# Table split ahead of the logits, column sums between two mixes, late copies one slot earlier: a router-and-LoRA kernel on one core

## The chip, the cores and the metric

One core of one Trainium2 chip runs the whole program. The metric is device time in microseconds (us) of one execution. Five engines work side by side: TensorE (PE; its weight loads are listed as PEld), VectorE (DVE), ScalarE (ACT), GpSimd (POOL) and SyncE (SP), which here only issues transfers.

## What is computed

```python
# cond: x is (128, 32, 512), cond_128 is (128, 128)
h = gelu(cond_128 @ W0 + b0); h = gelu(h @ W1 + b1)
att = softmax(h @ W2 + b2)                      # (128, 8)
agg_w = einsum('bk,koi->boi', att, weight)      # a 32x32 mix for each of 128 rows
agg_b = att @ bias_k                            # (128, 32)
c = einsum('boi,bih->boh', agg_w, x) + agg_b[:, :, None]
# ffn with 8 experts of rank 16
base = c @ W_base.T + b_base
w = sparsemax(c @ W_router.T + b_router)
e = einsum('bser,bse,ero->bso', einsum('bsd,edr->bser', c, lora_A), w, lora_B)
out = x + base + e
```

## The kernel before, in words

The 4,096 tokens of x are 32 tiles of 128 rows (4 samples of 32 channels each). For a tile, TensorE mixes the channels with the block-diagonal matrix `mixm[:, t]` and gives the transposed result y in PSUM (`mix(t)`, 4 chunks). y is split into a high and a low part in float32r (`hi_y` on ScalarE, `lo_y` on VectorE), and `project(t)` multiplies it with `proj`, which holds W_base, lora_A and W_router side by side in two halves of 324 columns and is split in the same way (24 matmuls, three products for each of 4 chunks and 2 halves). VectorE turns the router's columns into sparsemax weights and scales the LoRA columns with them to g (`route`), g is transposed (for most tiles by a DMA that ScalarE issues), split, and multiplied with lora_B (`lora_out`) onto the same PSUM banks. GpSimd adds to x the constant row b_base and `ab_row`, the bias of the mix times the column sums of proj (`residual`); VectorE adds the PSUM result (`finish`) and SyncE stores the tile.

The mix's bias agg_b reaches the output through those **column sums**: `ones` times the sum over the four chunks of proj. GpSimd adds the chunks up as they arrive (L281 chunks 0 and 1, L285 chunk 2, L289 chunk 3 in two halves), TensorE sums over the partitions with a matmul of ones (L611, two halves, into banks 2 and 3, which are also tile 1's output banks), VectorE copies the small columns out (`csum_small`, L473) and ScalarE the base columns (`csum_base`, L383). `project(1)` waits for both copies, as its banks are theirs; GpSimd's router bias (L296 to L301) waits for `csum_small`.

The head of the program, up to the first `project`, is a chain through all engines. Loads are issued by SyncE in the order conditioning, proj chunk 0, `wk` (the mix table), chunk 1, constants, chunks 2 and 3, x tiles. TensorE makes two hidden layers and the logits; in the gaps it runs `first_tile(c, h)`, chunk c and half h of tile 0's product with proj taken without the mix (the result v0 is mixed afterwards, L655). VectorE adds the logits' bias and takes the maximum (L433, L435), splits the table into signed terms (`wk_signed` L438, `wk_terms` L440), and after ScalarE's exponential (L369) finishes the softmax (L443 to L450). TensorE transposes att (L593), and `aggregate` (L597) multiplies it with the table: 8 matmuls for the mix matrices and one for the bias. ScalarE (L355) and VectorE (L460) copy 8 small blocks each into `mixm` for tiles 0 to 7 (`EARLY`). Then TensorE runs `mix(1)`, v0's mix (L655), `mix(2)`, `project(1)`.

The mix matrices of tiles 8 to 31 are first copied as a whole to `agg_late` (L392, L531), then laid out by `late_mix`, two blocks on each of ScalarE and VectorE in slots t = 2 to 5 of their loops; `mix(8)`, issued at the end of `project(6)`, waits for them. A slot t of those two loops runs while TensorE works on tile t + 1. `lb_lo` (L534), the low part of lora_B, is made by VectorE in slot 1; `lora_out(0)`, inside `project(2)`, waits for it.

Each engine works through its own instructions in the order written. The last two tiles are cut up so that four column pieces are added and stored at the end: the middle of tile 31 from SyncE (L248), its two outer quarters from ScalarE's queue (L417, L418), and tile 30 in two halves, one from SyncE (L250) and one from ScalarE's queue (L420).

Of the kernel before, what the change touches and what calls it, by code (L numbers as in the profile page):

```python
# [8 lines left out]
ALU = mybir.AluOpType  # L9
# [10 lines left out]
def adaln_ffn_program(nc: bass.Bass, x, cond, wk, proj, b_row, lora_b, consts, out):  # L20
    TOK, D = x.shape
    TILES = TOK // P
    C = D // P
# [29 lines left out]
    with ctx:  # L53
# [160 lines left out]
        @block.sync  # L214
        def _(sp):
            def load(t):
                sp.dma_start(xs[:, t, :], x_t[t]).then_inc(x_in[t], 16)

            def store(t):
                sp.wait_ge(out_done, t + 1)  # L220
                sp.dma_start(out_t[t], xs[:, t, :]).then_inc(stored, 16)

            w = proj.shape[1] // C

            def load_proj(c):
                sp.dma_start(proj_raw[:, c, :], proj[:, c * w:(c + 1) * w]).then_inc(proj_in[c], 16)

            sp.dma_start(cond_sb[:, :], cond).then_inc(cond_in, 16)
            load_proj(0)
            sp.dma_start(wk_raw[:, :], wk).then_inc(wk_in, 16)  # L230
            load_proj(1)
            sp.dma_start(const_sb[:, :], consts).then_inc(const_in, 16)
            load_proj(2)
            load_proj(3)
            load(1)
            load(2)
            sp.dma_start(lb_raw[:, :], lora_b).then_inc(lb_in, 16)
            load(0)
            sp.dma_start(b_base[:, :], b_row.broadcast_to([P, D])).then_inc(b_row_in, 16)
            for t in range(3, AHEAD):  # L240
                load(t)
            for t in range(LAST - 1):
                if t + AHEAD < TILES:
                    load(t + AHEAD)
                store(t)
            xs_last = xs[:, LAST:TILES + 1, :].rearrange("p t d -> p (t d)")
            sp.wait_ge(mid_done, 1)
            sp.dma_start(mid(out_t[LAST]), mid(xs_last)).then_inc(stored, 16)  # L248
            sp.wait_ge(half_done, 1)
            sp.dma_start(out_t[LAST - 1][:, 0:BH], xs[:, LAST - 1, 0:BH]).then_inc(stored, 16)  # L250
            sp.wait_ge(stored, 16 * (TILES + 3))

        @block.gpsimd
        def _(pool):
# [27 lines left out]
            for c in range(2, C - 1):  # L282
                pool.wait_ge(proj_in[c], 16)
                pool.wait_ge(proj_added, c - 1)
                nc.gpsimd.tensor_tensor(proj_sum[:, :, :], proj_sum[:, :, :], raw(c), ALU.add).then_inc(proj_added, 1)  # L285
            pool.wait_ge(proj_in[C - 1], 16)
            pool.wait_ge(proj_added, C - 2)
            for h in range(2):
                nc.gpsimd.tensor_tensor(proj_sum[:, h, :], proj_sum[:, h, :], raw(C - 1)[:, h, :], ALU.add).then_inc(proj_sum_done, 1)  # L289
# [13 lines left out]
            lo_proj(1)  # L303
            pool.wait_ge(abias_done, SPT)
# [3 lines left out]
            lo_proj(2)  # L308
# [8 lines left out]
        def _(act):  # L317
# [78 lines left out]
            for t in range(1, LAST - 1):  # L396
                hi_y(t + 2)
                if t - 1 in BY_DMA:
                    join_g(t - 1)
                if t in BY_DMA:  # L400
                    part_g(t)
                scale_csum(t + 1)
                if t not in BY_DMA:
                    hi_gT(t, ps_gT(t), t + 1)
                if 2 <= t <= 5:
                    for j, s in quadrants[2 * t - 4:2 * t - 2]:
                        cp = late_mix(nc.scalar.copy, j, s)
                    if t == 5:
                        cp.then_inc(mixm_act, 1)
# [7 lines left out]
            act.dma_start(row[:, 0, 0:QUARTER], outer(xs_last)[:, 0]).then_inc(stored, 16)  # L417
# [5 lines left out]
        def _(dve):  # L423
            def lo_proj(c):
# [6 lines left out]
            dve.wait_ge(lg_mm, 1)  # L431
            dve.wait_ge(cond_in, 16)
            nc.vector.tensor_tensor(lg[:, :], ps_lg, b2, ALU.add).then_inc(soft, 1)  # L433
            dve.wait_ge(soft, 1)
            nc.vector.tensor_reduce(nmx[:, :], lg[:, :], AX_X, ALU.max, negate=True).then_inc(soft, 1)  # L435

# [4 lines left out]
                                           ALU.mult, ALU.add).then_inc(wk_split, 1)  # L441
            dve.wait_ge(exp_done, 1)
# [29 lines left out]
            dve.wait_ge(csum_mm, 1)  # L472
            nc.vector.tensor_copy(csum_small, ps_csum_small).then_inc(csum_small_done, 1)  # L473

# [5 lines left out]
            lo_y(1)  # L480
            dve.wait_ge(ones8_set, 1)
# [38 lines left out]
            for t in range(LAST - 1):  # L520
# [11 lines left out]
                elif t == 1:  # L532
# [5 lines left out]
                elif t <= 5:  # L538
                    for j, s in quadrants[2 * t - 4:2 * t - 2]:
                        cp = late_mix(nc.vector.tensor_copy, j, s)  # L540
                    if t == 5:
# [22 lines left out]
        def _(pe):  # L564
# [25 lines left out]
            first_tile(1, 1)  # L590
            pe.wait_ge(att_done, 1)
            pe.wait_ge(const_in, 16)
            nc.tensor.transpose(ps_attT, att[:, :, :, :].bitcast(F32).rearrange("p g n k -> p (g n k)"), ident).then_inc(att_mm, 1)  # L593
            first_tile(2, 0)
# [10 lines left out]
            first_tile(2, 1)  # L605
            for h in range(2):
                first_tile(3, h)
            pe.wait_ge(ones_set, 1)
            for h in range(2):
                pe.wait_ge(proj_sum_done, h + 1)  # L610
                mm = nc.tensor.matmul(ps_csum[:, h, :], ones[:, :], proj_sum[:, h, :], start=True, stop=True)  # L611
            mm.then_inc(csum_mm, 1)

# [43 lines left out]
            mm.then_inc(proj_mm, 1)  # L657
            pe.wait_ge(abias_done, SPT)
# [112 lines left out]
```

## Time and profile before

| | |
|---|---|
| median of 3 runs | 183.14 us (182.26 to 183.59) |
| the profiled execution, whole | 183.92 us |
| its span in the profile | 182.1 us |
| TensorE busy | 175.3 us (96%) |
| VectorE, GpSimd, ScalarE busy | 110.0, 98.2, 84.2 us |
| mean granted TensorE clock | 0.989 of full speed |

The span runs from the first to the last recorded instruction; 183.92 - 182.1 = 1.8 us of the execution lie outside it. Busy shares are means over the span; the granted clock is given as a share of 2.4 GHz, so 0.50 is 1.2 GHz. In the profile's views L12 is line 12 of the code above, and in the rows "[0.44 <-DVE x L9]" after an instruction says that its engine sat idle for 0.44 us before it and that VectorE's line 9 ended that.

### The profile page before, as it was taken

The page shows a single profiled execution, that of the slowest core. Times are in us where ns is not written, and L with a number is a line of the kernel's source. Part 1 is how long each engine was busy: PE and PEld are TensorE (multiplying, and loading weights), DVE is VectorE, ACT ScalarE, POOL GpSimd, SP SyncE. Part 2 cuts the span into 40 slices and gives each one's busy share as a digit, 9 for nine tenths or more (in the row PEclk, how much of TensorE's full clock was granted, in tenths as well). Part 3 has the DMA queues.
Part 4 walks back from the last instruction along what each step waited for, and adds up shares of the span by engine and source line. Part 5 has one row for each costly group of instructions (what it writes and reads, how often), then busy time and mean ns, then how long its engine had stood idle before and what let it go on. Part 6 is the DMA issues. An engine that isn't in the chain of part 4 may idle for free.

```text
span 182.1 us, 3420 instructions
## 1 busy us (share of the span) xinstructions
PE 175.3 (96%) x1243; PEld 170.3 (94%) x1243; DVE 110.0 (60%) x386; ACT 84.2 (46%) x181; POOL 98.2 (54%) x87
## 2 busy tenths in 40 slices
PE   7799999999899999999999999999999999999992
PEld 7357999999799999999999999999999999999992
DVE  0765777876645566655555566655555666555583
ACT  3756534677455445433455445433455345433410
POOL 8594994555424555544444555544444555547560
PEclk9969999999999999999999999999999999999999
DMA  6992004344314434433343433332344334220205
GB/s 187 378 322 86 4 14 131 115 130 119 102 58 133 131 115 131 131 88 103 86 133 130 129 115 134 109 107 92 98 130 131 127 121 131 72 76 10 105 4 173
DMA packets 18704, 21.36 MB, mean 117 GB/s; under 512 B 8992, under 2 KB 9888, under 8 KB 18688
## 3 DMA queue, kind: packets, MB, share of 16 engines
q1 hardware_dynamic: 10480, 19.08, 31.5%
q10 hardware_dynamic: 8208, 2.07, 4.9%
q8 instruction: 10, 0.16, 0.5%
q14 instruction: 6, 0.05, 0.1%
HBM read 10.98 MB, written 8.39 MB: 106 GB/s over the span
## 4 chain that ended last, share of the span: by engine, by line
PE 91%; DVE 4%; ACT 2%; ACTq 1%; issue 0%; DVEq 0%; POOL 0%; POOLq 0%
PE ps_o L630 55%; PE ps_y L615 15%; PE ps_o L641 11%; PE ps_o L573 3%; PE ps_o L696 2%; PE ps_o L567 2%; DVE wk_terms L440 1%; DVE lb_lo L534 1%; ACTq L342 1%; PE ps_o L655 1%; PE ps_o L611 1%; ACT mixm L206 1%; PE ps_o L702 0%; ACT ab_row L329 0%; DVE y_lo L477 0%
## 5 line engine op out<-in xcount | busy, mean ns | idle before, releaser
L269 POOL TENSOR_TENSOR xs<-xs,ab_row 128x512 f32<-128x512 f32 x32 | 40.9, 1277 | 67.4 <-ACT ab_row L329 67.4
L630 PE MATMUL ps_o<-proj_hi,y_hi 128*128 128x324 f32 x240 | 58.0, 323 | 0.0
L630 PE MATMUL ps_o<-proj_lo,y_hi 128*128 128x324 f32 x240 | 55.1, 311 | 0.0
L630 PE MATMUL ps_o<-proj_hi,y_lo 128*128 128x324 f32 x240 | 54.9, 310 | 0.0
L517 DVE TENSOR_TENSOR xs<-ps_o,xs 128x512 f32<-128x512 f32 x30 | 20.7, 691 | 46.0 <-PE ps_o L641 46.0
L272 POOL TENSOR_TENSOR xs<-xs,b_base 128x512 f32<-128x512 f32 x32 | 41.3, 1291 | 4.9 <-POOL xs L269 0.5
L630 PEld LDWEIGHTS ps_o<-proj_lo,y_hi 128*128 128x128 f32 x240 | 40.5, 188 | 0.0
L630 PEld LDWEIGHTS ps_o<-proj_hi,y_lo 128*128 128x128 f32 x240 | 40.4, 188 | 0.0
L329 ACT ACTIVATE ab_row<-csum,abias 128x512 f32<-128x512 f32 x32 | 23.2, 724 | 34.3 <-issue 34.2
L320 ACT CAST y_hi<-ps_y 128x512 fp32r<-128x512 f32 x31 | 18.2, 587 | 44.5 <-PE ps_y L615 44.5
L630 PEld LDWEIGHTS ps_o<-proj_hi,y_hi 128*128 128x128 f32 x240 | 38.2, 189 | 0.0
L615 PE MATMUL ps_y<-mixm,xs 128*128 128x128 f32 x248 | 32.8, 275 | 0.7 <-ACT mixm L206 0.7
L615 PEld LDWEIGHTS ps_y<-mixm,xs 128*128 128x128 f32 x248 | 31.3, 191 | 1.3 <-ACT mixm L206 0.9
L477 DVE TENSOR_TENSOR y_lo<-ps_y,y_hi 128x512 fp32r<-128x512 f32 x31 | 21.4, 691 | 2.2 <-ACT y_hi L320 2.1
L641 PE MATMUL ps_o<-lb_hi,gT_hi 128*128 128x256 f32 x62 | 17.3, 279 | 0.2 <-DVE lb_lo L534 0.2
L641 PE MATMUL ps_o<-lb_lo,gT_hi 128*128 128x256 f32 x62 | 17.1, 276 | 0.0
L641 PE MATMUL ps_o<-lb_hi,gT_lo 128*128 128x256 f32 x62 | 17.1, 276 | 0.0
L347 ACT COPY gT<-gT_parts 128x256 uint16<-128x256 uint16 x27 | 13.3, 493 | 0.1
L641 PEld LDWEIGHTS ps_o<-lb_hi,gT_hi 128*128 128x128 f32 x62 | 11.6, 188 | 0.4 <-DVE lb_lo L534 0.4
L641 PEld LDWEIGHTS ps_o<-lb_hi,gT_lo 128*128 128x128 f32 x62 | 11.6, 188 | 0.0
L641 PEld LDWEIGHTS ps_o<-lb_lo,gT_hi 128*128 128x128 f32 x62 | 11.6, 188 | 0.0
L340 ACT COPY g_parts<-g 128x256 uint16<-128x256 uint16 x27 | 10.9, 402 | 0.2 <-DVE g L510 0.2
(100 smaller groups left out, 163.7 us busy)
## 6 DMA issues: line engine op xcount, KB each, us to landing
xs<-x_in_dram SPq DMA_DIRECT2D x32, 256.0 KB, 3.0
out_dram<-xs SPq DMA_DIRECT2D x30, 256.0 KB, 2.0
proj_raw<-proj_dram SPq DMA_DIRECT2D x4, 388.0 KB, 4.5
gT_parts<-g_parts ACTq DMA_TRANSPOSE x27, 2.3
lb_raw<-lora_b_dram SPq DMA_DIRECT2D x1, 256.0 KB, 5.8
b_base<-b_row_dram SPq DMA_DIRECT2D x1, 256.0 KB, 6.7
cond_sb<-cond_dram SPq DMA_DIRECT2D x1, 206.0 KB, 2.6
wk_raw<-wk_dram SPq DMA_DIRECT2D x1, 192.0 KB, 3.9
```

What stands on the lines that cost most here:

```text
L269: nc.gpsimd.tensor_tensor(xs[:, t, :], xs[:, t, :], ab_row[:, t % 2, :], ALU.add).then_inc(x_ab_done, 1)
L272: nc.gpsimd.tensor_tensor(xs[:, t, :], xs[:, t, :], b_base[:, :], ALU.add).then_inc(x_sum_done, 1)
L320: nc.scalar.copy(y_hi[:, t % 2, :, :], ps_y(t % 2)).then_inc(y_hi_done, 1)
L329: nc.scalar.activation(ab_row[:, t % 2, :].rearrange("p (h n) -> p h n", h=2), csum_base, ACT.Copy, scale=abias[:, t, :]).then_inc(ab_row_ ...
L340: nc.scalar.copy(g_parts[:, p, :, :], g[:, p, :].bitcast(U16).rearrange("p (n h) -> p h n", h=2)).then_inc(parted, 1)
L347: nc.scalar.copy(gT[:, p, :].bitcast(U16).rearrange("p (n h) -> p h n", h=2), gT_parts[:, p, :, :]).then_inc(joined, 1)
L477: nc.vector.tensor_tensor(y_lo[:, t % 2, :, :], ps_y(t % 2), y_hi[:, t % 2, :, :].bitcast(F32), ALU.subtract).then_inc(y_lo_done, 1)
L517: nc.vector.tensor_tensor(xs[:, t, :].rearrange("p (h n) -> p h n", h=2), ps_base(t), xs[:, t, :].rearrange("p (h n) -> p h n", h=2), ALU. ...
L573: mm = nc.tensor.matmul(ps_out(0)[:, h, 0:HALF], proj_raw[:, c, 2 * HALF:], proj_raw[:, c, h * HALF:(h + 1) * HALF], start=(c == 0), stop= ...
L615: return nc.tensor.matmul(ps[:, c, :], xs[:, t, c * P:(c + 1) * P], mixm[:, t, :], start=True, stop=True)
L630: mm = nc.tensor.matmul(ps_half(t, h), a[:, t % 2, c, :], b[:, c, h, :], start=(m < 2), stop=(m >= 6 * C - 2), skip_group_check=True)
L641: mm = nc.tensor.matmul(ps_base(t)[:, h], a[:, t % 2, :], b[:, h * BH:(h + 1) * BH], start=False, stop=(n == 2), skip_group_check=True)
```

## The change

- VectorE's table split (`wk_signed`, `wk_terms`) comes before the logits' bias and maximum instead of after them.
- TensorE runs `first_tile(2, 0)` before it waits for att, and `first_tile(2, 1)` between att's transpose and the aggregation.
- GpSimd adds chunk 3 to the sum in one instruction of 648 columns instead of two of 324; its `lo_proj(2)` comes before the router bias instead of after it.
- TensorE's column sums move from before `mix(1)` to between v0's mix and `mix(2)`; VectorE's `csum_small` copy moves behind `lo_y(1)`.
- `lb_lo` moves from slot 1 to slot 0 of VectorE's loop; the late copies run in slots 1 to 4 instead of 2 to 5, on both engines.
- One outer quarter of the last tile is issued by SyncE, between its middle and tile 30's half, instead of by ScalarE's queue.

```diff
--- before.py
+++ after.py
@@ -246,6 +246,9 @@
             xs_last = xs[:, LAST:TILES + 1, :].rearrange("p t d -> p (t d)")
             sp.wait_ge(mid_done, 1)
             sp.dma_start(mid(out_t[LAST]), mid(xs_last)).then_inc(stored, 16)
+            row = out_t[LAST].rearrange("p (h n) -> p h n", h=2)
+            sp.wait_ge(outer_done, 1)
+            sp.dma_start(row[:, 0, 0:QUARTER], outer(xs_last)[:, 0]).then_inc(stored, 16)
             sp.wait_ge(half_done, 1)
             sp.dma_start(out_t[LAST - 1][:, 0:BH], xs[:, LAST - 1, 0:BH]).then_inc(stored, 16)
             sp.wait_ge(stored, 16 * (TILES + 3))
@@ -279,14 +282,11 @@
             pool.wait_ge(proj_in[0], 16)
             pool.wait_ge(proj_in[1], 16)
             nc.gpsimd.tensor_tensor(proj_sum[:, :, :], raw(0), raw(1), ALU.add).then_inc(proj_added, 1)
-            for c in range(2, C - 1):
+            for c in range(2, C):
                 pool.wait_ge(proj_in[c], 16)
                 pool.wait_ge(proj_added, c - 1)
-                nc.gpsimd.tensor_tensor(proj_sum[:, :, :], proj_sum[:, :, :], raw(c), ALU.add).then_inc(proj_added, 1)
-            pool.wait_ge(proj_in[C - 1], 16)
-            pool.wait_ge(proj_added, C - 2)
-            for h in range(2):
-                nc.gpsimd.tensor_tensor(proj_sum[:, h, :], proj_sum[:, h, :], raw(C - 1)[:, h, :], ALU.add).then_inc(proj_sum_done, 1)
+                nc.gpsimd.tensor_tensor(proj_sum[:, :, :], proj_sum[:, :, :], raw(c),
+                                        ALU.add).then_inc(proj_added if c < C - 1 else proj_sum_done, 1)
 
             def router_bias(tiles, done):
 
@@ -301,11 +301,11 @@
                                         ALU.add).then_inc(zb_done, 1)
 
             lo_proj(1)
+            lo_proj(2)
             pool.wait_ge(abias_done, SPT)
             pool.wait_ge(csum_small_done, 1)
             pool.wait_ge(cond_in, 16)
             router_bias(slice(0, EARLY), 1)
-            lo_proj(2)
             lo_proj(3)
             residual(0)
             residual(1)
@@ -402,10 +402,10 @@
                 scale_csum(t + 1)
                 if t not in BY_DMA:
                     hi_gT(t, ps_gT(t), t + 1)
-                if 2 <= t <= 5:
-                    for j, s in quadrants[2 * t - 4:2 * t - 2]:
+                if t <= 4:
+                    for j, s in quadrants[2 * t - 2:2 * t]:
                         cp = late_mix(nc.scalar.copy, j, s)
-                    if t == 5:
+                    if t == 4:
                         cp.then_inc(mixm_act, 1)
             scale_csum(LAST)
             hi_gT(LAST, ps_gT_last, LAST)
@@ -414,7 +414,6 @@
             row = out_t[LAST].rearrange("p (h n) -> p h n", h=2)
             xs_last = xs[:, LAST:TILES + 1, :].rearrange("p t d -> p (t d)")
             act.wait_ge(outer_done, 1)
-            act.dma_start(row[:, 0, 0:QUARTER], outer(xs_last)[:, 0]).then_inc(stored, 16)
             act.dma_start(row[:, 1, BH - QUARTER:BH], outer(xs_last)[:, 1]).then_inc(stored, 16)
             act.wait_ge(half_done, 2)
             act.dma_start(out_t[LAST - 1][:, BH:D], xs[:, LAST - 1, BH:D]).then_inc(stored, 16)
@@ -428,17 +427,17 @@
 
             dve.wait_ge(proj_in[0], 16)
             nc.vector.tensor_copy(proj_hi[:, 0, :, :], raw(0)).then_inc(proj_hi_done[0], 1)
-            dve.wait_ge(lg_mm, 1)
+
             dve.wait_ge(cond_in, 16)
-            nc.vector.tensor_tensor(lg[:, :], ps_lg, b2, ALU.add).then_inc(soft, 1)
-            dve.wait_ge(soft, 1)
-            nc.vector.tensor_reduce(nmx[:, :], lg[:, :], AX_X, ALU.max, negate=True).then_inc(soft, 1)
-
             dve.wait_ge(wk_in, 16)
             nc.vector.tensor_scalar(wk_signed[:, :], wk_raw[:, :], sign[0:ROWS], None, ALU.mult).then_inc(wk_split, 1)
             dve.wait_ge(wk_split, 1)
             nc.vector.scalar_tensor_tensor(wk_terms[:, :], wk_raw[:, :], is_lo[0:ROWS], wk_signed[:, :].bitcast(F32),
                                            ALU.mult, ALU.add).then_inc(wk_split, 1)
+            dve.wait_ge(lg_mm, 1)
+            nc.vector.tensor_tensor(lg[:, :], ps_lg, b2, ALU.add).then_inc(soft, 1)
+            dve.wait_ge(soft, 1)
+            nc.vector.tensor_reduce(nmx[:, :], lg[:, :], AX_X, ALU.max, negate=True).then_inc(soft, 1)
             dve.wait_ge(exp_done, 1)
             nc.vector.reciprocal(rsum[:, :], esum[:, :]).then_inc(soft, 1)
             dve.wait_ge(soft, 3)
@@ -469,15 +468,14 @@
                 q = slice(CH * s, CH * s + CH)
                 nc.vector.tensor_copy(abias[q, :, 0], ps_abias[q].rearrange("p (t s) -> p s t", s=SPT)[:, s]).then_inc(abias_done, 1)
             lo_proj(0)
-            dve.wait_ge(csum_mm, 1)
-            nc.vector.tensor_copy(csum_small, ps_csum_small).then_inc(csum_small_done, 1)
-
             def lo_y(t):
                 dve.wait_ge(y_hi_done, t)
                 nc.vector.tensor_tensor(y_lo[:, t % 2, :, :], ps_y(t % 2), y_hi[:, t % 2, :, :].bitcast(F32),
                                         ALU.subtract).then_inc(y_lo_done, 1)
 
             lo_y(1)
+            dve.wait_ge(csum_mm, 1)
+            nc.vector.tensor_copy(csum_small, ps_csum_small).then_inc(csum_small_done, 1)
             dve.wait_ge(ones8_set, 1)
             dve.wait_ge(const_in, 16)
 
@@ -529,16 +527,15 @@
                 if t == 0:
                     late = slice(P // 2, P)
                     nc.vector.tensor_copy(agg_late[late], ps_agg[late, :, SPT * EARLY:]).then_inc(agg_dve, 1)
-                elif t == 1:
                     dve.wait_ge(lb_hi_done, 1)
                     nc.vector.tensor_tensor(lb_lo[:, 0:D], lb_raw[:, :], lb_hi[:, 0:D].bitcast(F32),
                                             ALU.subtract).then_inc(lb_lo_done, 1)
                     dve.wait_ge(mixm_zeroed, 2)
                     dve.wait_ge(agg_dve, 1)
-                elif t <= 5:
-                    for j, s in quadrants[2 * t - 4:2 * t - 2]:
+                elif t <= 4:
+                    for j, s in quadrants[2 * t - 2:2 * t]:
                         cp = late_mix(nc.vector.tensor_copy, j, s)
-                    if t == 5:
+                    if t == 4:
                         cp.then_inc(mixm_dve, 1)
                 if t - 1 in LATE:
                     finish(t - 1)
@@ -588,10 +585,11 @@
             first_tile(0, 1)
             first_tile(1, 0)
             first_tile(1, 1)
+            first_tile(2, 0)
             pe.wait_ge(att_done, 1)
             pe.wait_ge(const_in, 16)
             nc.tensor.transpose(ps_attT, att[:, :, :, :].bitcast(F32).rearrange("p g n k -> p (g n k)"), ident).then_inc(att_mm, 1)
-            first_tile(2, 0)
+            first_tile(2, 1)
             def aggregate(n, ps):
                 q, at = slice(n // 4 * CH, n // 4 * CH + CH), n % 4 * P
                 return nc.tensor.matmul(ps, wk_terms[q, at:at + P], attT[q, :], start=True, stop=True)
@@ -602,15 +600,8 @@
             for n in range(NG):
                 mm = aggregate(n, ps_agg[:, n, :])
             mm.then_inc(agg_mm, 1)
-            first_tile(2, 1)
             for h in range(2):
                 first_tile(3, h)
-            pe.wait_ge(ones_set, 1)
-            for h in range(2):
-                pe.wait_ge(proj_sum_done, h + 1)
-                mm = nc.tensor.matmul(ps_csum[:, h, :], ones[:, :], proj_sum[:, h, :], start=True, stop=True)
-            mm.then_inc(csum_mm, 1)
-
             def mix_chunk(t, c, ps):
                 return nc.tensor.matmul(ps[:, c, :], xs[:, t, c * P:(c + 1) * P], mixm[:, t, :], start=True, stop=True)
 
@@ -655,6 +646,11 @@
                 mm = nc.tensor.matmul(ps_half(0, h), mixm[:, 0, :], v0[:, h, :], start=True, stop=True,
                                       skip_group_check=True)
             mm.then_inc(proj_mm, 1)
+            pe.wait_ge(ones_set, 1)
+            pe.wait_ge(proj_sum_done, 1)
+            for h in range(2):
+                mm = nc.tensor.matmul(ps_csum[:, h, :], ones[:, :], proj_sum[:, h, :], start=True, stop=True)
+            mm.then_inc(csum_mm, 1)
             pe.wait_ge(abias_done, SPT)
             mix(2)
             for t in range(1, LAST - 1):
```

## Rows read from the trace of the kernel before

**Rows 1.** The page's chain that ended last: shares of the span by engine.

```profile
PE 91%; DVE 4%; ACT 2%; ACTq 1%; issue 0%; DVEq 0%; POOL 0%; POOLq 0%
```

**Rows 2.** The chain in order of time, TensorE before project(1): start, length, what.

```profile
14.45 1.09 PE ps_o L611 x4
15.54 0.89 PE ps_y L615 x8
16.43 1.09 PE ps_o L655 x4
...
18.41 1.79 PE ps_o L630 x12
```

**Rows 3.** Stretches: length, busy time of PE, PEld, DVE, ACT, POOL; clock, DMA, GB/s.

```profile
10.80:10.90 0.10, 0.10 (x5) 0.03 (x2) 0.00 (x0) 0.00 (x0) 0.10 (x1) 0.84 1.51 287
...
14.20:14.30 0.10, 0.10 (x2) 0.02 (x1) 0.10 (x1) 0.00 (x0) 0.00 (x0) 0.59 1.01 389
```

**Rows 4.** Timeline of the head: start, length, engine, line, what [idle before it].

```profile
1.65 0.42 SPq L230 DMA_DIRECT2D wk_raw<-wk_dram  x1
...
6.02 0.17 DVE L433 TENSOR_TENSOR lg<-ps_y,cond_sb 128x8 f32<-128x8 f32 x1 [0.77 <-PE ps_y L587]
6.22 0.16 DVE L435 TENSOR_REDUCE nmx<-lg 128x1 f32<-128x8 f32 x1
6.30 0.47 DVE L438 TENSOR_SCALAR wk_signed<-wk_raw,cond_sb 96x512 fp32r<-96x512 f32 x1
...
6.63 1.56 POOL L281 TENSOR_TENSOR proj_sum<-proj_raw 128x648 f32<-128x648 f32 x1 [1.89 <-DMA proj_raw<-proj_dram]
6.81 1.93 DVE L440 SCALAR_TENSOR_TENSOR wk_terms<-wk_raw,cond_sb,wk_signed 96x512 fp32r<-96x512 f32 x1
...
6.97 0.25 ACT L369 ACTIVATE ps_y<-lg,nmx 128x8 f32<-128x8 f32 x1
7.16 0.19 ACT L369 ACTIVATION_READ_ACCUMULATOR ps_y<-lg,nmx 128x1 f32 x1
...
8.67 0.15 DVE L443 RECIPROCAL rsum<-esum 128x1 f32<-128x1 f32 x1
...
9.48 0.32 PE L593 MATMUL ps_y<-const_sb,att 128*96 128x128 f32 x1 [1.58 <-DVE att L450]
...
11.00 2.27 DVE L460 COPY mixm<-ps_o 32x64 f32<-32x64 f32 x8 [0.89 <-PE ps_o L597]
```

**Rows 5.** The tile wk_raw: issue to landing of its one transfer.

```profile
DMA to landing us min/median/max: 3.9/3.9/3.9
```

**Rows 6.** Timeline: GpSimd's last sums, and what follows the column sums.

```profile
10.30 1.69 POOL L289 TENSOR_TENSOR proj_sum<-proj_sum,proj_raw 128x324 f32<-128x324 f32 x2
...
15.58 0.30 DVE L473 COPY csum<-ps_o 128x136 f32<-128x136 f32 x1 [0.56 <-PE ps_o L611]
...
16.52 0.31 POOL L300 TENSOR_TENSOR zb<-zb,cond_sb 128x64 f32<-128x64 f32 x1
...
16.95 0.59 ACT L383 COPY csum<-ps_o 128x512 f32<-128x512 f32 x1
...
17.70 0.16 DVE L494 TENSOR_TENSOR ps_o<-ps_o,zb 128x8 f32<-128x8 f32 x1
...
18.98 0.29 DVE L510 TENSOR_TENSOR g<-hb,ps_o 128x128 f32<-128x128 f32 x1
```

**Rows 7.** Timeline: TensorE's weight load of the first LoRA product.

```profile
25.84 0.19 PEld L641 LDWEIGHTS ps_o<-lb_hi,gT_hi 128*128 128x128 f32 x1 [0.44 <-DVE lb_lo L534]
```

**Rows 8.** Tile 8's mix: in the chain in order of time, then in the timeline.

```profile
48.95 1.16 PE ps_y L615 x8
...
48.95 1.16 PE L615 MATMUL ps_y<-mixm,xs 128*128 128x128 f32 x8 [0.68 <-ACT mixm L206]
```

**Rows 9.** Timeline of the end: VectorE's last additions, ScalarE's last store.

```profile
178.65 0.74 DVE L561 TENSOR_TENSOR xs<-ps_o,xs 128x256 f32<-128x256 f32 x2
...
179.64 0.44 ACTq L420 DMA_DIRECT2D out_dram<-xs  x1
```

## The prediction

> **What bounds the kernel now.** I read the chain that ended last first: 91% of the span is TensorE's own work [rows 1]. So a change is worth what it takes out of TensorE's waits, out of its slow stretches, and off the ends. Next I went through TensorE's part of the chain up to `project(1)`, the point from which tiles follow one another evenly: column sums 1.09, `mix(1)` 0.89, v0's mix 1.09, then `project(1)` from 18.41 [rows 2]. Third, the granted clock. In the slice 10.80 to 10.90 it is 0.84 on average, so it fell from full to half (2.4 to 1.2 GHz) at about 10.87; in the slice 14.20 to 14.30 it is 0.59, so it came back at about 14.28 [rows 3]. For 3.41 us TensorE worked at half speed, on work that lay on the chain: 1.71 us lost. Before the fall it had sat idle for 1.58 us, waiting for VectorE's att [rows 4].
>
> Fourth, why att was late. VectorE had the maximum at 6.38 (6.22 + 0.16) and ScalarE the exponential's sum at 7.35 (7.16 + 0.19), but the reciprocal started at 8.67: the table's second split, `wk_terms`, stood in front of it for 1.93. It began at 6.81 and ended at 8.74. GpSimd's first sum had begun at 6.63 and ended at 8.19, which is 0.55 before `wk_terms` did [rows 4]. I read this as a split that waited until the sum was over and then took 0.55. Last, I looked for TensorE's waits in the loop: 0.44 before `lora_out(0)`, for `lb_lo` [rows 7], and 0.68 before `mix(8)`, for ScalarE's late copies [rows 8].
>
> **The head, step by step.** Times are of a changed execution that starts like the profiled one. The table's transfer was issued at 1.65 and took 3.9, so it lies there at 5.55 [rows 4, 5]. `wk_signed` (0.47 [rows 4]) can run from 5.60 to 6.07 and `wk_terms` starts at 6.11, half a microsecond before GpSimd's first sum. I take 0.55 for it alone; 0.47, the other split of the same shape, and 1.93, the whole row of before, are the ends. So it ends at 6.66. Queued behind it now are the logits' bias and maximum, on which ScalarE's exponential waits: both took 0.36 (6.02 to 6.38) and end at 7.05 instead of 6.38. ScalarE started the exponential at 6.97 in any case [rows 4], so only 0.12 of that counts: exponential 7.09, its sum 0.38 later (6.97 to 7.35) at 7.47, reciprocal 7.50 instead of 8.67. From reciprocal to transpose it was 0.81 (8.67 to 9.48), from transpose to the copies into `mixm` 1.52 (9.48 to 11.00) [rows 4]. That gives the transpose at 8.31 and the copies at 9.83. `first_tile(2, 0)`, pulled ahead, fills TensorE's idle time up to the transpose, and `first_tile(2, 1)` takes the place that `first_tile(2, 0)` had behind it: both cost nothing, covered by waits for VectorE.
>
> The copies take 2.27 on VectorE [rows 4] and end at 12.10; `mix(1)` starts at 12.13. It was not these copies that held it before but TensorE's own slow work up to 15.54 [rows 2]. What TensorE has left to cover them is the two halves of chunk 3's first tile, 1.09 by the same shape in [rows 2], from 9.8 to 10.9. So a new idle time of about 1.2 us appears before `mix(1)`. Then 0.89, 1.09 and 1.09 for `mix(1)`, v0's mix and the column sums bring us to 15.20. GpSimd's sums are no hindrance: its last ended at 11.99 (10.30 + 1.69) [rows 6], and one instruction of 648 columns instead of two of 324 leaves that within 1.69 either way; it has until 14.11.
>
> Now the cost of the later column sums. `csum_small` follows 0.04 after them and takes 0.30, up to 15.54; `csum_base` (0.59 [rows 6]) follows on ScalarE up to 16.19. Both were covered before by work between the column sums and `project(1)`; the cover left is `mix(2)`, 15.20 to 16.09. So `project(1)` starts at 16.22 instead of 18.41: 2.19 less, with 0.13 of new wait in it. Behind `csum_small` also hangs tile 0's routing: the router bias was ready 0.95 after it (15.88 to 16.83), and g took 1.57 from there (17.70 to 19.27) [rows 6]. That puts g at 18.06, and TensorE wants it for the transpose after 12 matmuls, 1.79 [rows 2] after 16.22, at 18.01. With the handover I charge 0.1. `lo_proj(2)` before the router bias keeps GpSimd busy while it would only wait for `csum_small`: nothing. The head gives 2.19 - 0.1 = 2.1.
>
> All this assumes full clock. 1.71 of the 2.1 are the slow stretch that no longer comes; the rest is earlier att.
>
> In the Trainium skill, the page SBUF — State Buffer (section SBUF: two separate sides) says that VectorE instructions with two SBUF inputs and GpSimd instructions take a shared port pair whole, and that the second blocks until the first is done. Our `wk_terms` row agrees (1.93, ended 0.55 after the sum). By that rule the first sum, ready at 6.63, now waits 0.03 for `wk_terms`; without it, nothing. The time forecast is the same by both, but the rule makes a rival, below.
>
> **The loop.** `lb_lo` in slot 0 is ready well before `lora_out(0)`: the wait of 0.44 goes. What it pushes back is VectorE's `route(1)`; g of tile 1 is wanted a whole tile later, so I put nothing, and 0.44 given back as the other end. Late copies in slots 1 to 4 are done one tile earlier than now, and ScalarE's were late by 0.68; behind that wait `mix(8)` itself took 1.16 where `mix(1)` took 0.89 [rows 2, 8], another 0.27. That is 0.95. In slot 1 the copies come before `hi_y(4)` on ScalarE, whose product is wanted a tile later: nothing, at worst the same 0.95 given back as a wait elsewhere.
>
> **The end.** ScalarE's last store was issued at 179.64, after two others on its queue, while its data was ready at 179.39 (178.65 + 0.74) [rows 9]. With one fewer ahead of it, 0.2 less. SyncE takes the transfer between two of its own, and its half of tile 30 may slip by some 0.05; it was issued earlier than ScalarE's. Ends: 0 and 0.25.
>
> **Sum.** 2.1 + 0.44 + 0.95 + 0.2 = 3.7 off a span of 182.1: 178.4. With the 1.8 outside the span, 180.2. The profiled execution took 183.92, which is 0.78 above the median of the runs shown, so against the median the change is worth 2.9, or 1.6%.
>
> **The rivals.**
> *The clock falls once all the same.* The new idle time before `mix(1)` is about 1.2 us; the one that preceded the fall of before was 1.58 [rows 3, 4]. That it is shorter, and that TensorE is busy without a break from chunk 1 to 10.9, speaks against a fall; that the two are of one size speaks for it. A slow stretch as long as that of before, over the column sums and what follows, costs 1.71: 181.9.
>
> *The table split loses its place.* If `wk_terms` starts after 6.63, it ends at 8.74 as before, with the logits now behind it: bias and maximum at 9.13, reciprocal at 9.58, transpose at 10.39, copies 11.91 to 14.18, `project(1)` 4.09 after `mix(1)` as above at 18.30. The head gives 0.1 and the time is 182.2. Against it: half a microsecond of room by [rows 4, 5]. The page named above is the rule behind it.
>
> *The loop's waits only move.* Head and end as forecast, the 0.95 lost to a later ScalarE: 181.2.
>
> *Slower: the clock falls and is not soon given back.* In [rows 3] it came back after 3.41 of work without a wait. After the change the low stretch would hold an idle time of 1.2 and the waits for `csum_base` and g. If it lasted twice as long, 6.8 us, it would cost 3.4: 183.6, over the median. The point that decides is 5.9 us at half clock, which cost the 2.9 gained; over 1% slower needs 9.5 us. Against it: TensorE has work for nearly the whole of that time.
>
> **How the numbers follow.** Forecast 58%, clock falls once 22%, split loses its place 8%, clock low for longer 7%, loop's waits move 5%. About 1% is what a measurement of this kernel can tell from no change, so faster means below 181.3 and slower above 185.0. The forecast and part of the loop's case lie below: 0.61. The clock's first case, the split's, half of the loop's and most of the long low stretch lie within: 0.35. Slower: 0.04. The forecast's own range is 179.4 to 181.2 (0.1 for `wk_terms`, 0.1 for g, 0.05 at the end, and 0.5 that I allow for runs that differ, as those of before do by 1.33; upward 0.44 or the 0.95 given back). For 8 in 10 it reaches up over the clock's case and the split's: 179.4 to 182.3. One caution: the runs of before reach down to 182.26, which is 1.66 below the profiled execution, close to the 1.71 that the low stretch cost. Perhaps the clock did not fall in every run; then the change is worth less against those, though its own time is the same.
>
> **What would show it.** Right: `wk_terms` starting near 6.1 and about 0.55 long; the reciprocal near 7.5, the transpose near 8.3; no clock of 0.5 before the end; `mix(1)` near 12.1 after an idle time of 1.2; `project(1)` near 16.2; no wait for `lb_lo` or for late copies; ScalarE's last store right after its data. Wrong: a low clock anywhere in 11 to 18, `wk_terms` of nearly 2 us, or TensorE waiting for `csum_base` by more than some 0.2.

## The result

The changed kernel takes 181.79 us (median of 21 runs, 181.16 to 183.74), the kernel before 183.14 (21 runs, 181.55 to 186.07). The ratio is 0.9946, 95% interval 0.992 to 0.9972: faster by half a per cent, where 1.6% and 180.2 us were forecast. The ratios here and below leave out executions more than 1.5% above the fastest of their kernel, among them the slowest of those of the kernel before that fell to half clock.

Two lines of the page of after, its span and its chain by engine, the latter beside [rows 1]:

```profile
span 180.6 us, 3419 instructions
...
PE 91%; DMA 3%; DVE 2%; ACT 1%; issue 1%; SPq 0%; DVEq 0%
```

The whole execution took 182.39, its span 180.6 where 178.4 was forecast. TensorE's share is the same; new is a DMA of 3%, the load of the table, at the head of the chain.

The end and the loop came out as forecast. A place to measure from are the 12 matmuls of `project(1)` behind tile 0's transpose; in the chain of before, in order of time, they are this row:

```profile
20.31 1.81 PE ps_o L630 x12
```

From 20.31 to the end of the span are 161.8. After has them at 20.46 (below) and ends 160.1 later: 1.7 less, where the sum had 0.44 + 0.95 + 0.2 = 1.59. The end of after, beside [rows 9]:

```profile
177.40 0.75 DVE L558 TENSOR_TENSOR xs<-ps_o,xs 128x256 f32<-128x256 f32 x2
...
178.18 0.34 ACTq L419 DMA_DIRECT2D out_dram<-xs  x1
```

The data is ready at 178.15 and the last store is issued 0.03 later, where before it stood 0.25. Neither the wait for `lb_lo` nor the one for the late copies is in the profile of after. So the whole miss is in the head, ahead of 20.5. The timeline of after there, beside [rows 4, 6]:

```profile
6.96 0.48 DVE L433 TENSOR_SCALAR wk_signed<-wk_raw,cond_sb 96x512 fp32r<-96x512 f32 x1 [0.45 <-DMA wk_raw<-wk_dram]
7.47 0.75 DVE L435 SCALAR_TENSOR_TENSOR wk_terms<-wk_raw,cond_sb,wk_signed 96x512 fp32r<-96x512 f32 x1
7.80 1.84 POOL L284 TENSOR_TENSOR proj_sum<-proj_raw 128x648 f32<-128x648 f32 x1 [3.05 <-DMA proj_raw<-proj_dram]
8.14 0.15 DVE L438 TENSOR_TENSOR lg<-ps_y,cond_sb 128x8 f32<-128x8 f32 x1
...
8.96 0.16 DVE L442 RECIPROCAL rsum<-esum 128x1 f32<-128x1 f32 x1 [0.46 <-ACT ps_y L369]
...
9.78 0.31 PE L591 MATMUL ps_y<-const_sb,att 128*96 128x128 f32 x1
...
11.30 2.28 DVE L459 COPY mixm<-ps_o 32x64 f32<-32x64 f32 x8 [0.89 <-PE ps_o L595]
...
13.68 1.13 PE L606 MATMUL ps_y<-mixm,xs 128*128 128x128 f32 x8 [1.15 <-ACT mixm L355]
...
15.74 1.25 PE L652 MATMUL ps_o<-proj_sum,ones 128*128 128x324 f32 x4
...
17.03 0.30 DVE L478 COPY csum<-ps_o 128x136 f32<-128x136 f32 x1 [0.87 <-PE ps_o L652]
17.36 0.59 ACT L383 COPY csum<-ps_o 128x512 f32<-128x512 f32 x1 [1.93 <-DVE csum L478]
17.46 0.44 POOL L296 TENSOR_TENSOR zb<-abias,csum 128x32 f32<-128x32 f32 x2 [0.72 <-issue]
...
18.16 0.53 PE L621 MATMUL ps_o<-proj_hi,y_hi 128*128 128x324 f32 x2 [0.28 <-issue]
```

The table landed at 6.85 instead of 5.55 (the issue, which the change leaves where it was, came at 1.64, and the landing 5.2 later). What stands behind it moved along: `wk_terms` (0.75) starts ahead of GpSimd's first sum, which is long in its place (1.84, where [rows 4] have 1.56), but the copies start at 11.30, not at 9.83, and `project(1)` at 18.16, not at 16.22. The clock is full throughout (mean 1.000). The chain in order of time from `mix(1)` on, beside [rows 2]:

```profile
13.68 1.13 PE ps_y L606 x8
14.81 1.09 PE ps_o L646 x4
15.90 1.09 PE ps_o L652 x4
16.99 0.89 PE ps_y L606 x8
18.16 2.01 PE ps_o L621 x12
20.17 0.28 PE ps_o L627
20.46 1.79 PE ps_o L621 x12
```

`mix(1)` (1.13 where the same without a wait is 0.89) and the first 12 matmuls of `project(1)` (2.01 where the next 12 take 1.79) are longer: both follow an idle TensorE (1.15 and 0.28 in the timeline).

### The profile page after: what moved, and what is told of

It is laid out like the page before. It is cut to its first block, busy times and chain, and to the rows that moved or that the text cites. A ratio compares the mean times of both kernels' runs of the same rounds, so it can differ in the third digit from the quotient of the medians.

```text
span 180.6 us, 3419 instructions
## 1 busy us (share of the span) xinstructions
PE 174.2 (96%) x1243; PEld 169.8 (94%) x1243; DVE 108.8 (60%) x386; ACT 84.2 (47%) x181; POOL 99.3 (55%) x86
## 3 DMA queue, kind: packets, MB, share of 16 engines
HBM read 10.98 MB, written 8.39 MB: 107 GB/s over the span
## 4 chain that ended last, share of the span: by engine, by line
PE 91%; DMA 3%; DVE 2%; ACT 1%; issue 1%; SPq 0%; DVEq 0%
PE ps_o L621 59%; PE ps_y L606 15%; PE ps_o L632 11%; DMA wk_raw<-wk_dram 3%; PE ps_o L692 2%; ACT mixm L355 1%; PE ps_o L646 1%; PE ps_o L652 1%; PE ps_o L698 0%; DVE wk_terms L435 0%; PE ps_o L627 0%; PE ps_o L570 0%; DVE xs L554 0%; DVE wk_signed L433 0%; SPq L226 0%
## 5 line engine op out<-in xcount | busy, mean ns | idle before, releaser
L272 POOL TENSOR_TENSOR xs<-xs,ab_row 128x512 f32<-128x512 f32 x32 | 41.4, 1294 | 66.0 <-ACT ab_row L329 66.0
L320 ACT CAST y_hi<-ps_y 128x512 fp32r<-128x512 f32 x31 | 18.2, 587 | 41.3 <-PE ps_y L606 41.2
```

The costliest lines, as they stand in the source:

```text
L272: nc.gpsimd.tensor_tensor(xs[:, t, :], xs[:, t, :], ab_row[:, t % 2, :], ALU.add).then_inc(x_ab_done, 1)
L320: nc.scalar.copy(y_hi[:, t % 2, :, :], ps_y(t % 2)).then_inc(y_hi_done, 1)
```

## The experiments

Theory A: the loads land earlier or later from one execution to the next, and the profile that the prediction was made from was an early one. Theory B: the changed order delays them. The kernel before, profiled once more, nothing changed (`before_again`):

> The kernel before, profiled once more. Theory A (the loads land earlier or later from one execution to the next, and the first profile of the kernel before was an early one): the table lands later than 5.55 in another execution, up to about 6.9 as in the profile of the changed kernel, the table's second split then starts before GpSimd's first sum and takes about 0.6 to 0.75 instead of 1.93, and the half clock may be missing. Theory B (the changed order itself delays the loads): the table lands at 5.5 to 5.6 again, the split takes 1.9, and the clock falls near 10.9.

182.34 us, span 180.5, full clock. The timeline, where the table landed at about 6.3:

```profile
4.59 0.51 DVE L430 CAST proj_hi<-proj_raw 128x648 fp32r<-128x648 f32 x1 [4.59 <-DMA proj_raw<-proj_dram]
...
6.42 0.17 DVE L433 TENSOR_TENSOR lg<-ps_y,cond_sb 128x8 f32<-128x8 f32 x1 [1.33 <-PE ps_y L587]
...
7.21 0.75 DVE L440 SCALAR_TENSOR_TENSOR wk_terms<-wk_raw,cond_sb,wk_signed 96x512 fp32r<-96x512 f32 x1
7.32 2.07 POOL L281 TENSOR_TENSOR proj_sum<-proj_raw 128x648 f32<-128x648 f32 x1 [2.57 <-DMA proj_raw<-proj_dram]
...
7.88 0.15 DVE L443 RECIPROCAL rsum<-esum 128x1 f32<-128x1 f32 x1
...
8.70 0.31 PE L593 MATMUL ps_y<-const_sb,att 128*96 128x128 f32 x1
...
12.24 1.55 PE L611 MATMUL ps_o<-proj_sum,ones 128*128 128x324 f32 x4 [0.25 <-POOL proj_sum L289]
```

And its chain at tile 3's first mix, the next place at which TensorE works without a wait again:

```profile
20.79 0.89 PE ps_y L615 x8
```

This is theory A, and more. Now the split starts 0.11 ahead of the sum, so it takes 0.75 instead of 1.93, and it is the sum that is long, 2.07. The reciprocal comes at 7.88 and att's transpose at 8.70, earlier than the 8.67 and 9.48 of [rows 4] although the table came 0.8 later. `mix(3)` starts at 20.79; in the first profile of before it was 22.12 (20.31 + 1.81), and the forecast amounts to 20.0 (2.1 before that). So the kernel before, unchanged, was here within 0.8 of what the change was to bring, with a table that landed 0.8 later. In the sessions of these experiments 23 of 67 executions of the kernel before had a mean clock near 0.99, as the first profile had, and a median of 184.6; the other 44 ran at full clock, median 182.6 (two executions of over 290 us are left out).

The changed kernel once more (`after_again`):

> The changed kernel, profiled once more. Theory A: the table's landing differs from the 6.85 of the first profile by some tenths to 1.3 us, and project(1) moves with it, about 11.3 us behind the landing. Theory B: it lands near 6.85 again.

181.89 us, span 180.1; the table landed at about 6.3 (issue at 1.65, landing 4.7 later). The chain:

```profile
17.63 2.02 PE ps_o L621 x12
...
21.71 0.89 PE ps_y L606 x8
```

`project(1)` starts 11.3 behind the landing, as in the first profile of after. And with a landing of the table like that in `before_again`, `mix(3)` starts at 21.71, 0.9 us after that of the kernel before. That 0.9 is no clean price: chunk 0, for whose first tile the logits wait, landed about 1 us earlier in `before_again` (VectorE's cast of it starts at 4.59, here at 5.56).

The loop's and the end's part alone (`loop_end`):

```diff
-                if 2 <= t <= 5:          # ScalarE; VectorE alike, lb_lo in slot 0
-                    for j, s in quadrants[2 * t - 4:2 * t - 2]:
+                if t <= 4:
+                    for j, s in quadrants[2 * t - 2:2 * t]:
...
+            sp.wait_ge(outer_done, 1)
+            sp.dma_start(row[:, 0, 0:QUARTER], outer(xs_last)[:, 0]).then_inc(stored, 16)
```

> The kernel before with only the loop's part (lb_lo in slot 0, late copies in slots 1 to 4) and the end's part (one outer quarter on SyncE). Both theories expect the 0.44 + 0.95 + 0.2 of the sum, 1.6 us less, a ratio of about 0.991, as no load has a part in it. If these waits only move it is 0.996 or more.

Ratio 0.9921 (0.988 to 0.9962), 1.4 us: more than the whole change gives. Two of its 12 executions had the half clock. Its profile also shows that a split which starts after GpSimd's sum, and a late att with it, do not always bring the half clock; this execution ran at full clock:

```profile
6.93 1.60 POOL L284 TENSOR_TENSOR proj_sum<-proj_raw 128x648 f32<-128x648 f32 x1 [2.18 <-DMA proj_raw<-proj_dram]
7.15 1.93 DVE L442 SCALAR_TENSOR_TENSOR wk_terms<-wk_raw,cond_sb,wk_signed 96x512 fp32r<-96x512 f32 x1
...
9.81 0.32 PE L594 MATMUL ps_y<-const_sb,att 128*96 128x128 f32 x1 [1.62 <-DVE att L452]
```

The head's part alone, all edits ahead of `project(1)` (`head`):

> The kernel before with only the head's part: table split first, first-tile order, column sums after v0's mix. The prediction's 2.1 us would be a ratio of 0.9885. Theory A: the gain is there only against executions of the kernel before whose clock falls; against the others the head is even or worse, so 0.997 to 1.003. Theory B: the same size, but with late loads in the profile of every execution of it and early ones in those of the kernel before.

0.9994 (0.9957 to 1.003): nothing. All 12 executions ran at full clock, with a median of 183.09; executions of the kernel before at full clock had 182.69. The head as changed removes the half clock; against executions at full clock it gains nothing, and the 0.4 that it is behind them lies within the spread. A step shows in its profile that had been costed at nothing; the table had landed early, at about 5.3:

```profile
8.12 0.27 DVE L447 SCALAR_TENSOR_TENSOR att<-ps_y,rsum,att 128x48 fp32r<-128x48 f32 x1
...
8.97 0.81 PE L569 MATMUL ps_o<-proj_raw 128*128 128x324 f32 x2 [0.65 <-DMA proj_raw<-proj_dram]
9.62 0.27 PE L590 MATMUL ps_y<-const_sb,att 128*96 128x128 f32 x1
```

Att was ready at 8.39. TensorE waited for chunk 2 up to 8.97, and att's transpose stood behind that chunk's first tile until 9.62.

Then the head's parts one by one. Theory S: the column sums lost their cover. Theory T: the split in front of the logits gives back what it gains. The table split and the first-tile order alone (`head_att`):

> The kernel before with the table split first and the changed order of the first tiles; the column sums stay where they were. Theory S (the head's gain is eaten by the later column sums, which leave the cover of the copies into mixm): without that part the gain shows, median 181.9 to 182.3 against 183.1 of the kernel before, a ratio near 0.994. Theory T (putting the split ahead of the logits itself gives back what it gains, as logits, maximum and exponential then follow the split instead of running beside it): median 182.7 to 183.0. Both expect no execution at half clock before the end.

0.9945 (0.9914 to 0.9976), median 181.74, theory S and a little below its range; all but one of 12 executions at full clock (that one had a mean clock of 0.95 and took 182.22; no trace shows where). The table split alone, TensorE's order as before (`table_first`):

```diff
-            dve.wait_ge(lg_mm, 1)
             dve.wait_ge(cond_in, 16)
+            dve.wait_ge(wk_in, 16)
+            nc.vector.tensor_scalar(wk_signed[:, :], wk_raw[:, :], sign[0:ROWS], None, ALU.mult).then_inc(wk_split, 1)
+            ...
+            dve.wait_ge(lg_mm, 1)
             nc.vector.tensor_tensor(lg[:, :], ps_lg, b2, ALU.add).then_inc(soft, 1)
```

> The kernel before with the table split first alone, TensorE's order untouched. If pulling chunk 2's first tile ahead of att's transpose puts the wait for that chunk's load in front of it, this is 0.2 to 0.5 us faster than the same with the changed order; if not, the two are within 0.2. TensorE is idle longer before the transpose, so a half clock in some executions is possible.

0.9928 (0.9893 to 0.9963), median 181.64, full clock in all 12; executions of the kernel before at full clock, measured beside it, had 182.16. So the whole gain of the head is this edit; what the first-tile order adds lies within the intervals. The column sums' part alone (`head_sums`; with it go GpSimd's single sum of chunk 3, `lo_proj(2)` and `csum_small`, as in the change):

```diff
-            for h in range(2):
-                pe.wait_ge(proj_sum_done, h + 1)
-                mm = nc.tensor.matmul(ps_csum[:, h, :], ...)
-            mm.then_inc(csum_mm, 1)
...
             mm.then_inc(proj_mm, 1)            # v0's mix
+            pe.wait_ge(proj_sum_done, 1)
+            for h in range(2):
+                mm = nc.tensor.matmul(ps_csum[:, h, :], ...)
+            mm.then_inc(csum_mm, 1)
             pe.wait_ge(abias_done, SPT)
```

> The kernel before with the column sums' part alone (after v0's mix, whole sums, lo_proj(2) earlier). Theory S: executions at full clock are 0.4 to 0.8 us slower than those of the kernel before at full clock (182.7), and a third of the executions still has the half clock, as att is as late as before. Theory T: no difference at full clock, 182.7.

1.0058 (1.0015 to 1.0102), slower by 1 us; 5 of 12 executions had the half clock. The price at full clock was more than expected: 183.48 against 182.16. The timeline:

```profile
10.28 2.27 DVE L457 COPY mixm<-ps_o 32x64 f32<-32x64 f32 x8 [0.88 <-PE ps_o L593]
...
12.65 1.13 PE L605 MATMUL ps_y<-mixm,xs 128*128 128x128 f32 x8 [0.60 <-ACT mixm L352]
...
14.71 1.25 PE L651 MATMUL ps_o<-proj_sum,ones 128*128 128x324 f32 x4
...
17.16 0.54 PE L620 MATMUL ps_o<-proj_hi,y_hi 128*128 128x324 f32 x2 [0.30 <-issue]
```

TensorE idles 0.60 before `mix(1)` and again 0.30 before `project(1)`, and the sums stand between. This is theory S. GpSimd's share of the edit is not what costs: in the first profile of after its sum ended at 13.04, 2.7 before the column sums start, and it sat idle for 0.72 before the router bias. The same turned round, the changed kernel with the column sums' part taken back, GpSimd's share included (`no_sums`):

> The changed kernel without the column sums' part: they stand before the first mix again, in two halves, everything else as changed. Theory S (the column sums lost their cover): 0.8 to 1.2 us faster than the changed kernel's 181.8, so 180.6 to 181.0, no half clock; in the profile the column sums run while the copies into mixm run, and the idle time of 1.1 us before the first mix is gone. Rival (the parts simply do not add up, as the waits of the loop come back when the head is early): 181.5 or more, with waits of TensorE between 18 and 60 us.

0.9894 (0.9851 to 0.9937), median 181.13, against the 0.9946 of the whole change; just above the range of theory S. In its profile the table landed at about 6.3 again; timeline, then the chain's row:

```profile
5.65 0.50 DVE L432 CAST proj_hi<-proj_raw 128x648 fp32r<-128x648 f32 x1 [5.65 <-DMA proj_raw<-proj_dram]
...
6.32 0.28 PE L588 MATMUL ps_y<-cond_sb,h 128*128 128x8 f32 x2
...
7.63 0.16 DVE L440 TENSOR_TENSOR lg<-ps_y,cond_sb 128x8 f32<-128x8 f32 x1
...
10.85 2.29 DVE L462 COPY mixm<-ps_o 32x64 f32<-32x64 f32 x8 [0.89 <-PE ps_o L599]
...
11.98 1.55 PE L612 MATMUL ps_o<-proj_sum,ones 128*128 128x324 f32 x4
...
13.37 1.05 PE L616 MATMUL ps_y<-mixm,xs 128*128 128x128 f32 x8
...
20.53 0.89 PE ps_y L616 x8
```

The sums run while the copies into `mixm` run, and `mix(1)` starts 0.2 after these end. `mix(3)` starts at 21.71 in `after_again` and at 20.53 here, with table and chunk 0 landing within 0.1 us of each other in the two: the place of the sums costs 1.2. (Against the 20.79 of `before_again` there is no such comparison, as chunk 0 was about 1 us earlier there.) This execution shows theory T too: TensorE had the logits at 6.60 (6.32 + 0.28), but VectorE adds their bias at 7.63, behind the split. What that costs by itself was not measured; with it, `table_first` is still a gain.

Two experiments on the half clock. GpSimd waits for the split, nothing else (`lock_free`):

```diff
             pool.wait_ge(proj_in[1], 16)
+            pool.wait_ge(wk_split, 2)
             nc.gpsimd.tensor_tensor(proj_sum[:, :, :], raw(0), raw(1), ALU.add).then_inc(proj_added, 1)
```

> The kernel before, where GpSimd's first sum waits until VectorE has split the table; nothing else is changed. Theory P (the split takes 1.93 whenever GpSimd's first sum starts before it, and the half clock follows from att being late by that): the split takes 0.6 to 0.75 in the profile, no execution has the half clock, median 182.3 to 182.7; the column sums may wait some 0.5 for GpSimd. Rival: the half clock comes from loads that land late, whatever the split does; then a third of the executions still has it, and the median stays near 183.1.

0.9985 (0.9948 to 1.0022), median 182.58, full clock in all 12. So it is a split behind GpSimd's sum that makes att late, and with it the clock can fall; but GpSimd's sums are late now, and TensorE's column sums wait for them, so that no time is gained:

```profile
8.24 1.56 POOL L282 TENSOR_TENSOR proj_sum<-proj_raw 128x648 f32<-128x648 f32 x1 [3.49 <-DVE wk_terms L441]
...
12.65 1.54 PE L612 MATMUL ps_o<-proj_sum,ones 128*128 128x324 f32 x4 [0.23 <-POOL proj_sum L290]
```

TensorE's wait filled, att untouched (`filled_wait`):

```diff
             first_tile(1, 1)
+            keep_busy(10)
             pe.wait_ge(att_done, 1)
```

> The kernel before with ten more warm-up matmuls on zeros (1.1 us, no part of the result) in TensorE's wait for att. If it is the idle time in that wait that the half clock follows, no execution has it: the cluster at 184 to 186 us is gone and the median is 182.2 to 182.9, a few tenths above the kernel before at full clock where att was early. If late loads or something after the wait bring the half clock, about a third of the executions still has it.

0.9964 (0.9918 to 1.001), median 182.19, full clock in all 6, beside 4 of 11 executions of the kernel before with the half clock. Six are few, but with `lock_free` and `table_first` it is 30 executions without one, each of a kernel in which that wait is shortened or filled. In the one profile of `filled_wait` the split was ahead (0.75) and att early, so no trace shows the filler beside a late att.

Last, the versions that the findings point to: table split, loop and end, with TensorE's order and the sums as before (`table_loop_end`):

> The kernel before with the table split first, the loop's part and the end's part; TensorE's order and the column sums as before. If the pulled first tile of chunk 2 costs something when its load is late, this is 0.1 to 0.4 faster than the same with the changed first-tile order: 180.4 to 180.8. If it is worth what it was meant for, the other one is faster by as much.

0.9877 (0.9832 to 0.9923), median 180.8: better than the kernel before and, with intervals that just touch, than the changed one. It is 0.3 below `no_sums`, which differs from it by the first-tile order alone; that lies within the intervals. The head of its profile, in which the table landed early:

```profile
6.13 0.75 DVE L437 SCALAR_TENSOR_TENSOR wk_terms<-wk_raw,cond_sb,wk_signed 96x512 fp32r<-96x512 f32 x1
...
8.46 0.31 PE L594 MATMUL ps_y<-const_sb,att 128*96 128x128 f32 x1
...
12.84 1.05 PE L616 MATMUL ps_y<-mixm,xs 128*128 128x128 f32 x8
...
15.64 0.54 PE L631 MATMUL ps_o<-proj_hi,y_hi 128*128 128x324 f32 x2
```

The split starts at 6.13 and the transpose at 8.46, as the prediction had them for such a landing (6.11, 8.31); `project(1)` comes at 15.64, 0.6 before the 16.22 of the prediction's sum, which had the column sums moved. The same with the table's load issued ahead of chunk 0 (`table_landed_loop_end`):

> The same, and the table's load is issued before chunk 0 of proj, its split before chunk 0's cast on VectorE. If the table's landing sets the head (landing 5.3 to 6.9 in the profiles), the split ends near 6.1, att is 0.3 to 0.9 earlier and the time 0.3 to 0.8 below the same kernel with the old load order. If the logits, which wait behind chunk 0's first tile on TensorE, set it, no gain or a loss of up to 0.3.

0.9906 (0.9857 to 0.9955), median 181.02: no gain. The split was over at 5.8, but chunk 0 came later, and the logits wait for it on TensorE: the bias was added at 7.67, where it was 6.80 above.

## Why the prediction was wrong, point by point

The term that failed is the head's 2.1: alone, the head measured nothing (`head`, 0.9994). Two things in it were wrong, the execution that the sum started from and the place of the column sums, both below. The changed kernel's own time was missed too: of the 2.2 in the first span of after, 1.3 is the table's landing, 0.2 the split and 0.7 the stretch from `mix(1)` to `project(1)`.

**The table split, right.** It runs 0.75 long ahead of GpSimd's first sum, and no execution of the changed kernel fell to half clock. The 0.55 for it was too small by 0.2: it takes 0.75 also in `lock_free`, where GpSimd stands still.

**The loop and the end, right:** 1.59 forecast, 1.65 between the profiles, 1.4 by the ratio of `loop_end`. Not all of it is there in every execution: `before_again` has the wait before `mix(8)` and none for `lb_lo`.

**The execution that the sum started from, wrong.** "1.71 of the 2.1 are the slow stretch that no longer comes" took the profiled execution for the kernel. It was of the kind of the 23 in 67. The others lacked the slow stretch, and where the split was ahead of the sum, att was not late either. The caution at the end of the prediction said as much and was not let into the sum. Against executions at full clock the head had about 0.5 to give (`table_first`: 181.64 against 182.16).

**The landing at 5.55, wrong as a fixed number.** In the thirteen profiles with this load order it lies between 5.3 and 6.85. In both profiles of the changed kernel the head moves with it one for one (`project(1)` 11.3 later), as the table now stands first; in `head`, where chunk 2 was late, `project(1)` came 12.6 behind it. Of the 2.2 by which the first span of after exceeds the forecast 178.4 it made 1.3, of the 1.7 in `after_again` 0.8.

**The column sums' place, the step that failed.** The prediction put it as "the cover left is `mix(2)`" and charged 0.13 of wait, with 0.1 for g. It had itself found the hole of 1.2 us before `mix(1)` that the move opens, and named it only as a danger to the clock. It didn't ask what `project(1)` would be with the sums left in that hole: by its own rows GpSimd's last half sum ended at 11.99, so the sums would have been over near 12.5, `mix(1)` would have started 0.4 later than 12.13 and `project(1)` near 15.4, 0.8 earlier than 16.22. The move takes 1.09 of work out of a hole and puts it on the path. The half clock hid this in the profile of before: there TensorE's slow work, not the copies, held `mix(1)`. Measured: 1.0 us by `head_sums`, and half a per cent, 0.9 us, both between the ratios of `head_att` and `head` and between those of `no_sums` and of the whole change; only the first is clear of its interval by itself, but all three agree. With the sums left where they were, the same change takes 181.13, inside the 179.4 to 181.2 of the prediction.

**Restarts, left out.** After an idle TensorE the first group took 0.24 (`mix(1)`) and 0.22 (`project(1)`) longer; `csum_base` to `project(1)` took 0.21, not 0.03. The prediction had the first in its own rows, for `mix(8)`, and counted it only as a gain. Together with g, 0.28 for the transpose instead of 0.11, and less the 0.1 charged, these are the 0.7 by which the stretch from `mix(1)` to the second 12 matmuls of `project(1)` (13.68 to 20.46, 6.78) exceeds the forecast 6.1 (12.13 to 18.2). With the split's 0.2 that is the 0.9 that is left of either span's excess when the landing is taken out.

**First tiles at no cost, wrong in some executions:** chunk 2's load can land after att (`head`: 8.97 against 8.39).

**The rivals.** The clock never fell; "the table split loses its place" did not happen to the changed kernel but is what had happened to the kernel before. The loop's waits did not only move: `loop_end` keeps 1.4 of the 1.6.

What stays open: why the loads land up to 1.5 us apart, and why the clock falls after an idle wait of about 1.6 in one execution ([rows 3, 4]) and not in another (`loop_end`).

## What to carry to other kernels

Before a sum is made against one profiled execution, ask which of its stretches hang on a race or on the clock, and what the time is when they come out the other way; a spread of runs as wide as the price of one such stretch is the sign. When work is moved to another place on the bounding engine, ask first what it was covering: a wait that the move uncovers is paid in full, with a slow restart behind it. And an instruction pulled ahead of a waiting one brings its own wait along.

## What the runs showed of the hardware

A VectorE instruction with two SBUF inputs and a GpSimd instruction lengthened whichever started second: the split took 1.93 behind a GpSimd sum and 0.75 ahead of it, and then the sum took 1.7 to 2.1 instead of 1.56 where the two overlapped. That is the page SBUF — State Buffer of the Trainium skill (section SBUF: two separate sides), which has the second instruction blocked until the first is done; the runs agree to 0.2 (the split ended 0.55 after the sum, where it takes 0.75 alone). New was that the two start only 0.1 to 0.3 us apart in the profiles with the old order, so that the landing of the loads decides who is first, and that by way of a TensorE idle for 1.6 this can halve TensorE's clock for 3.41 us. With the late att it makes 2.1 us between the medians of the kernel before (184.64 and 182.56).
